# Row statistics of a state-space layer's input gathered into three groups, and a square root's Newton steps moved by one slot

### What does this kernel compute?

```python
def _layernorm(x, axis=-1, eps=1e-05):
    m = jnp.mean(x, axis=axis, keepdims=True)
    v = jnp.var(x, axis=axis, keepdims=True)
    return (x - m) / jnp.sqrt(v + eps)
...
            zxbcdt = x @ W_in.T
            ...
            xBC = _causal_conv_silu(xBC, conv_w)
            ...
            y = (Yd + Yoff).reshape(Bsz, L, H, P) + D[None, None, :, None] * xs
            y = y.reshape(Bsz, L, HID)
            yz = y * (z * jax.nn.sigmoid(z))
            yn = yz * jax.lax.rsqrt(jnp.mean(yz * yz, axis=-1, keepdims=True) + EPS) * norm_w
            return yn @ W_out.T
...
    x = x + _L0_attn_ref(_layernorm(x, axis=-1), ...)    # the state-space layer ("mixer")
    x = x + _L0_xattn_ref(_layernorm(x, axis=-1), ctx_512, ctx_512)
    x = x + _L0_ffn_ref(_layernorm(x, axis=-1), ...)     # mixture of experts, top 2 of 8
```

### What does the change do?

The statistics of a batch (`row_stats`: `bn_stats` of two tiles, `bn_aggr`, epsilon, guess) stood in slot -12 of that batch's own count, followed in the same slot by POOL's Newton steps. Now each tile's `bn_stats` is a piece of its own, and tiles are grouped 0-1, 2-3 and 4-15. The first group stands where it stood. The second takes slots -13 and -12, its guess stands in slot -11 and its Newton steps in slot -10. The third takes one tile in each of the slots -11 to 0 (slot 0 is the first group of heads of batch 0), its guess stands in slot 1 and its Newton steps, on 12 columns at once, in slot 2. Behind that no batch has statistics of its own. Apart from this, `rms_newton`, the Newton steps of the output's scale, stands one slot after `rms`, and `x_add` moves from slot 14 to slot 15.

```diff
@@ -42,6 +42,7 @@
 ITEMS = [(kh, par, t, quad) for kh in range(2) for par in range(2) for t in range(TPB) for quad in range(4)]
 ODD = [(quad + par) % 2 for kh, par, t, quad in ITEMS]
 LEAD = 5
+NORMED = [(0, 2, -44), (2, 4, -13), (4, 16, -11)]
 ROUTED = [(3, 0, 8), (6, 8, 14), (7, 14, 16)]
 
 
@@ -133,14 +134,21 @@
         put(f + 12, ("rstat", b, c, hf))
         if hf == 1:
             tile = b * TPB + c
-            put(f + 12, ("rms", tile), ("rms_newton", tile))
+            put(f + 12, ("rms", tile))
+            put(f + 13, ("rms_newton", tile))
             for part in range(4):
                 put(f + 9 + part, ("out", tile, part))
-            put(f + 14, ("x_add", tile))
+            put(f + 15, ("x_add", tile))
+
+    for g, (first, end, at) in enumerate(NORMED):
+        for tile in range(first, end):
+            put(at + (tile - first) * (g > 0), ("bn", tile))
+        done_at = at + (end - first) * (g > 0)
+        put(done_at, ("stats", g))
+        put(done_at + (g > 0), ("newton", g))
 
     for b in range(NB):
         r = PER_B * (b - 1)
-        put(r - 12, ("stats", b), ("newton", b))
         put(r - 6, ("xn", b, 0))
         put(r - 3, ("xn_turn", b, 0))
         put(r - 2, ("xn_copy", b, 0), ("xn", b, 1))
@@ -322,7 +330,9 @@
             expand = sb(st, "expand", [NH, NCZ // 2, P])
             ones = sb(st, "ones", [P, 1])
             xn = sb(st, "xn", [P, DIM])
-            stats = sb(st, "stats", [P, 24])
+            bn = sb(st, "bn", [P, NT, 6])
+            mv = sb(st, "mv", [P, NT, 2])
+            rows = sb(st, "rows", [P, 3, NT])
             rstats = sb(st, "rstats", [P, 4])
             xnT = [sb(st, f"xnT{i}", [P, KD, L]) for i in range(2)]
             conv = [sb(st, f"conv{i}", [P, 2, L]) for i in range(2)]
@@ -452,17 +462,6 @@
         by_gpsimd = [n for n, (c, t) in enumerate(PLACED) if t % 3 == 2]
         by_vector = [n for n, (c, t) in enumerate(PLACED) if t % 3 != 2]
 
-        def normalise(e, out_, tile, s, t):
-            return e.tensor_scalar(out_, x_sb[:, tile, :], s[:, 12 + 2 * t:13 + 2 * t], s[:, 18 + t:19 + t], ALU.subtract, ALU.mult)
-
-        def row_stats(e, own, b, s):
-            for t in range(TPB):
-                e.bn_stats(s[:, 6 * t:6 * t + 6], x_sb[:, b * TPB + t, :]) if t < TPB - 1 else own.settle(e.bn_stats(s[:, 6 * t:6 * t + 6], x_sb[:, b * TPB + t, :]))
-            e.bn_aggr(s[:, 12:14], s[:, 0:6])
-            own.settle(e.bn_aggr(s[:, 14:16], s[:, 6:12]))
-            own.settle(e.tensor_scalar(s[:, 16:18], s[:, 12:16].rearrange("p (t c) -> p t c", c=2)[:, :, 1], LN_EPS, None, ALU.add))
-            return root_guess(e, own, s[:, 16:18], s[:, 18:20], s[:, 20:22])
-
         def root_guess(e, own, v, y, tmp):
             own.settle(e.tensor_scalar(tmp.bitcast(I32), v.bitcast(I32), 1, None, ALU.arith_shift_right))
             return e.tensor_scalar(y.bitcast(I32), tmp.bitcast(I32), -1.0, float(0x5F3759DF), ALU.mult, ALU.add)
@@ -476,6 +475,10 @@
                 if i < 2:
                     own.settle(m)
             return m
+
+        def variance_guess(e, own, mv, rows, ts):
+            own.settle(e.tensor_scalar(rows[:, 0, ts], mv[:, ts, 1], LN_EPS, None, ALU.add))
+            return root_guess(e, own, rows[:, 0, ts], rows[:, 1, ts], rows[:, 2, ts])
 
         def channels(e, ps, at, b, col, width):
             for k in range(KD):
@@ -684,17 +687,25 @@
 
         def vector_mixer(e, own):
             for stage, *key in MIXER:
-                if stage == "stats":
-                    b, = key
-                    if b < 2:
-                        e.wait_ge(load_x[b], 16)
-                    row_stats(e, own, b, stats).then_inc(piece_done[stage], 1)
+                if stage == "bn":
+                    tile, = key
+                    if tile in (0, TPB):
+                        e.wait_ge(load_x[tile // TPB], 16)
+                    e.bn_stats(bn[:, tile, :], x_sb[:, tile, :]).then_inc(piece_done[stage], 1)
+                elif stage == "stats":
+                    first, end, _ = NORMED[key[0]]
+                    e.wait_ge(*done("bn", end - 1))
+                    for tile in range(first, end):
+                        m = e.bn_aggr(mv[:, tile, :], bn[:, tile, :])
+                    own.settle(m)
+                    variance_guess(e, own, mv, rows, slice(first, end)).then_inc(piece_done[stage], 1)
                 elif stage == "xn":
                     b, t = key
-                    e.wait_ge(*done("newton", b))
+                    tile = b * TPB + t
+                    e.wait_ge(*done("newton", min(b, 2)))
                     if b or t:
                         e.wait_ge(*done("xn_turn", b - 1 + t, 1 - t))
-                    normalise(e, xn[:, :], b * TPB + t, stats, t).then_inc(piece_done[stage], 1)
+                    e.tensor_scalar(xn[:, :], x_sb[:, tile, :], mv[:, tile, 0:1], rows[:, 1, tile:tile + 1], ALU.subtract, ALU.mult).then_inc(piece_done[stage], 1)
                 elif stage == "constants":
                     e.wait_ge(load_const, 16 * 11)
                     e.memset(ones[:, :], 1.0)
@@ -845,8 +856,9 @@
         def gpsimd_mixer(e, own):
             for stage, *key in MIXER:
                 if stage == "newton":
+                    first, end, _ = NORMED[key[0]]
                     e.wait_ge(*done("stats", *key))
-                    root_newton(e, own, stats[:, 16:18], stats[:, 18:20], stats[:, 20:22]).then_inc(piece_done[stage], 1)
+                    root_newton(e, own, rows[:, 0, first:end], rows[:, 1, first:end], rows[:, 2, first:end]).then_inc(piece_done[stage], 1)
                 elif stage == "scale_out":
                     e.wait_ge(load_const, 16 * 11)
                     e.wait_ge(load_w["out"], 16)
...
```

More of the change, by code:

```diff
@@ L1057, in scalar_attention @@
                     e.activation(weight[:, first:end, :], weight[:, first:end, :], ACT.Exp).then_inc(piece_done[stage], 1)
-        def variance_guess(e, own, mv, rows, ts):
-            own.settle(e.tensor_scalar(rows[:, 0, ts], mv[:, ts, 1], LN_EPS, None, ALU.add))
-            return root_guess(e, own, rows[:, 0, ts], rows[:, 1, ts], rows[:, 2, ts])
         def vector_attention(e, own):
```

### Where does the old version spend its time?

The page is one execution under the profiler, slowest core; times in us unless marked ns, Lnnn a source line. Parts: engine busy times, 40 slices in busy tenths (PEclk is TensorE's granted clock), DMA queues, the critical chain, the costliest instruction groups (busy, mean ns, idle before and its releaser), DMA issues.

```text
span 1639.4 us, 22753 instructions
## 1 busy us (share of the span) xinstructions
PE 1451.1 (89%) x7700; PEld 772.8 (47%) x7700; DVE 872.3 (53%) x1742; ACT 743.3 (45%) x1387; POOL 586.1 (36%) x912
## 2 busy tenths in 40 slices
PE   5889899898989899984689888886499999999997
PEld 4556565565656566642233333322444444444443
DVE  5767777767677777654676777753501111111111
ACT  2656566666656666662175665654011111111111
POOL 2355554646454554564022323213211222222221
PEclk9989999999999999986586877867599999999999
DMA  9000000000000000000200000000334433442422
GB/s 313 6 8 1 8 1 8 1 1 8 1 8 1 8 1 8 1 1 8 85 5 17 18 18 17 14 14 26 135 99 126 109 71 116 129 118 54 124 52 26
DMA packets 34512, 72.49 MB, mean 44 GB/s; under 512 B 12768, under 2 KB 17120, under 8 KB 33248
## 3 DMA queue, kind: packets, MB, share of 16 engines
q1 hardware_dynamic: 24464, 47.77, 8.3%
q0 software_dynamic: 8736, 20.45, 6.8%
q10 hardware_dynamic: 1200, 2.82, 0.5%
HBM read 148.49 MB, written 19.92 MB: 103 GB/s over the span
## 4 chain that ended last, share of the span: by engine, by line
PE 72%; DVE 13%; POOL 4%; issue 4%; ACT 3%; DMA 3%; SPq 1%; POOLq 0%; DVEq 0%; ACTq 0%
PE work_ps L482 13%; PE gate_ps L1328 8%; PE up_ps L1328 8%; PE down_ps L1316 8%; PE work_ps L558 8%; PE pv_ps L975 4%; PE decay_ps L568 4%; DVE conv L759 3%; PE work_ps L580 3%; PE turn_ps L487 3%; PE max_ps L948 3%; PE score_ps L964 2%; DVE maxes L1106 2%; PE mturn_ps L487 2%; PE work_ps L487 1%
## 5 line engine op out<-in xcount | busy, mean ns | idle before, releaser
L482 PE MATMUL work_ps<-xnT,w_in 128*128 128x256 f32 (+1 forms) x1216 | 304.3, 395 | 0.8 <-ACT xnT L592 0.8
L482 PEld LDWEIGHTS work_ps<-xnT,w_in 128*128 128x128 f32 (+1 forms) x1216 | 221.9, 191 | 67.1 <-issue 38.1
L683 POOL TENSOR_TENSOR mix<-decay,cbm 128x512 f32<-128x512 f32 x128 | 181.8, 1422 | 169.4 <-ACT decay L678 169.2
L1106 DVE TENSOR_REDUCE maxes<-max_ps 128x2 f32<-128x512 f32 x256 | 170.4, 686 | 85.5 <-PE max_ps L948 82.7
L1031 ACT ACTIVATE prob<-score_ps 128x512 f32<-128x512 f32 x256 | 146.2, 603 | 117.7 <-PE score_ps L964 116.6
L674 ACT ACTIVATE decay<-decay_ps 128x512 f32<-128x512 f32 x256 | 152.1, 594 | 99.8 <-PE decay_ps L568 77.0
L1458 POOL DMA_INDIRECT out_dram<-y_out,ids x39 | 61.8, 1586 | 337.4 <-DVE y_out L1427 258.5
L759 DVE SCALAR_TENSOR_TENSOR conv<-raw,conv_w,conv 128x256 f32<-128x256 f32 x240 | 168.2, 705 | 7.3 <-ACT conv L634 1.6
L1434 DVE TENSOR_TENSOR act<-gelu,up_ps 128x512 f32<-128x512 f32 x39 | 26.8, 688 | 269.8 <-PE up_ps L1328 269.8
L678 ACT ACTIVATE decay<-decay 128x512 f32<-128x512 f32 x256 | 161.4, 631 | 3.3
L683 DVE TENSOR_TENSOR mix<-decay,cbm 128x512 f32<-128x512 f32 x128 | 107.0, 837 | 101.5 <-PE work_ps L580 82.5
(11 more groups left out here) (247 smaller groups left out, 1986.3 us busy)
## 6 DMA issues: line engine op xcount, KB each, us to landing
w_e<-c_experts_dram SPq DMA_DIRECT2D x39, 3072.0 KB
normed_tokens<-r_xn SPq DMA_DIRECT2D x17, 256.0 KB, 3.1
out_dram<-x_sb SPq DMA_DIRECT2D x17, 256.0 KB, 3.2
x_sb<-x_dram SPq DMA_DIRECT2D x1, 3584.0 KB, 25.6
w_in<-c_w_inT_dram ACTq DMA_DIRECT2D x1, 2560.0 KB, 11.9
w_in<-c_w_inT_dram SPq DMA_DIRECT2D x1, 2048.0 KB, 11.8
w_out<-c_w_outT_dram SPq DMA_DIRECT2D x1, 2048.0 KB, 16.8
xbc<-c_select_dram SPq DMA_DIRECT2D x2, 512.0 KB, 11.6
```

The lines of the kernel that those rows point to most:

```text
L482: m = e.matmul(ps[0:width, at:at + L], w_in[:, k, col:col + width], xnT[b % 2][:, k, :], start=(k == 0), stop=(k == KD - 1))
L683: return e.tensor_tensor(four(mix[s % 5]), four(decay[s % 4]), cb, ALU.mult)
L1106: e.reduce_max(maxes[b % 2][:, t, first:first + 2], max_ps[n % 2][:, :].rearrange("p (h t) -> p h t", h=2), AX.X).then_inc(piece_done[stag ...
```

### How fast was the old version?

| | |
|---|---|
| time, median of 3 runs | 1635.72 us (1633.84 to 1637.11) |
| profiled execution, its own time | 1641.24 us |
| span in its profile | 1639.4 us |
| mean granted TensorE clock | 0.895 |
| PE busy | 1451.1 us (89%) |
| DVE busy | 872.3 us (53%) |
| ACT busy | 743.3 us (45%) |
| POOL busy | 586.1 us (36%) |
| chain that ended last, by engine | PE 72%, DVE 13%, POOL 4%, issue 4%, ACT 3%, DMA 3% |

### What was expected?

PE was taken to set the pace in the mixer's middle, DVE and ACT at the start. The sum was 1635.7 - 43 (middle) + 9 (start) = 1602 us, with a range of 1590 to 1618.

### Faster or slower?

Change in run time: -1.7%.

| | before | after |
|---|---|---|
| median time | 1634.78 us (4 runs, 1632.54 to 1637.11) | 1607.61 us (4 runs, 1604.62 to 1609.54) |
| ratio after to before | | 0.9832, 95% interval 0.9809 to 0.9856 |
| profiled execution: own time, span | 1641.24, 1639.4 us | 1604.62, 1602.8 us |
| mean granted TensorE clock | 0.895 | 0.906 |
| POOL busy, instructions | 586.1 us, x912 | 561.5 us, x852 |

The kernel is 27.2 us faster by the medians (1.7%). The two profiled executions differ by 36.6 us, since the one of before was slower than its median and the one of after the fastest of its four. Executions of one kernel also differ: the attention stage, from the last x_add to the last sweep for maxima, took 341.1 us before and 341.2 after, and 336.2 to 345.2 over all traces of this study.

A forecast was written before the change was run, and what follows sets the result against it.

The forecast's parts named there:

- The six stalls behind POOL's Newton steps: Mixer's middle, batches 2 to 7: PE's six waits for POOL's mix, 32.6 us in all, go away.
- DVE's share: Around the six stalls DVE is densely loaded, so it keeps 5 us of the gain as shorter waits.
- The size of the middle: Mixer's middle: 32.6 us of waits plus 6 x 2.5 us of clock, 47.6, less DVE's 5, leaves 43 us gained.
- The start: Added work at the start costs 9 us: 6 for twelve more bn_stats tiles, 3 for aggregates and POOL's Newton steps.
- The second part of the change: Later rms_newton and x_add cost zero: PE has no wait for them; their output bank is held a slot longer.
- The way to the other side: Mixer: DVE's convolutions about as late as POOL, stalls only change releaser, ending at 1643 us; chance of slower 0.04.

### Why the prediction came out right, and which of its terms were mis-sized

The prediction was 1602 us (1590 to 1618) and the time is 1607.61 us, with a ratio to before of 0.9832 (0.9809 to 0.9856).

**The main cause** is that in each of batches 2 to 7 one patch, in which DVE is busy without a pause, lost both the statistics on DVE (2.2 us) and the 12 Newton instructions on POOL that stood ahead of a mix (6.0 us). PE had idled 5.52 us there and had then run about 5.5 us of matmuls at the lower clock level; now it idles 1.44 us and keeps its clock. The batch period fell from 88.8 to 82.7 us.

**The six stalls behind POOL's Newton steps.** The prediction said that PE's waits for POOL's mix (32.6 us) come from Newton steps that wait for DVE's guess and stand ahead of the mix, and that they go. That held. With the second part of the change alone (rms_newton and x_add one slot later) the kernel took 1636.62 us and kept 32.5 us of these waits; with the grouped statistics alone it took 1603.80 us. With nothing changed but the number of Newton steps, one for three, it took 1606.18 us and its batch period was 83.3 us.

**DVE's share.** The step that was sized wrongly is the prediction's sentence that DVE is densely loaded around the stalls, so that it keeps 5 us of the gain as shorter waits. PE's waits for ACT, and through it for DVE's taps (the multiply-adds of the convolution), rose from 2.4 to 11.1 us, so 8.7 us were kept. More hangs on DVE than such a remainder says. With the input's Newton steps moved behind one mix and everything else as before, the kernel took 1618.39 us, a batch 85.5 us: just over half of the gain. With the statistics put back on DVE alone, in the changed kernel, it took 1635.98 us and a batch 88.7 us, so by the median the whole gain was gone. The parts do not add. Shortening the Newton steps nearly suffices, and yet DVE's 2.2 us alone undo everything. Two things that the traces show lie behind this. One is when POOL's mixes run. Six of DVE's taps took 4.74 us with two mixes of POOL beside them and 2.95 us without. With one Newton step for three, POOL reaches its mix after the taps, which take 1.51 and 1.52 us for three; with the statistics on DVE and no Newton steps, one of its mixes runs beside three of the taps, which then take 2.41 us. The other is the clock. In the changed kernel, with 1.44 us of idling in the patch, it stayed at 1.00 in every batch; with the statistics on DVE, idling of 1.18 and 1.55 us was followed by about 10 us at 0.50. That kernel's batch, 6.0 us longer than the changed kernel's, has 1.24 us more of idling and 4.78 us more in which PE is busy with the same matmuls. Why the clock falls after some short gaps and not after others was not settled.

**The size of the middle.** The prediction expected 32.6 us of waits and 15 us of clock (2.5 us a batch) to go, less the 5 us kept back, and came to 43 us. Measured by the batch period it is 6 x 6.1 = 36.6 us. Between one batch of each kernel, PE's idle time fell from 5.34 to 1.28 us and its busy time, for the same 549 matmuls, from 83.50 to 81.43 us. So the clock gave 2.07 us a batch, 12.4 us in six, and not 15; the waits gave 4.06 us a batch, 24.4 us in six, where 32.6 - 5 = 27.6 had been expected. The profiled execution of before shows 43 us for the middle, but that agreement is luck: its first batch period was 85.8 us where that of the kernel with rms_newton and x_add alone moved, otherwise the same there, was 81.8, since behind its first stall the clock stayed at 0.50 for 13.65 us instead of 6.8. The steady periods are the better measure.

**The start.** The prediction charged 9 us, 6 for twelve more tiles of statistics and 3 for aggregates and Newton steps. The first heads came at 73.24 us instead of 67.93, 5.3 us later, so the charge was 3.7 us too high. PE's longest wait there grew from 7.6 us (for ACT) to 11.1 us (for DVE's normalised rows). Besides the twelve tiles there is a wait that the prediction did not see. The second group's statistics moved one slot forward, ahead of the arrival of their data. In the changed kernel, by the timeline of DVE:

```profile
40.40 0.69 DVE L694 BATCH_NORM_STATS2 bn<-x_sb 128x6 f32<-128x512 f32 x1 [1.93 <-DMA x_sb<-x_dram]
```

The wide Newton steps in slot 2 did not stall PE's heads; POOL ended them at 70.0 us and its first mix followed at once.

**The second part of the change.** It was put at zero and measured at zero: with it alone the ratio to before was 1.0001 (0.9971 to 1.0031). POOL's idling for the output's scale fell from 85.9 to 26.0 us there, and nothing waited for it.

**The sum.** With the measured terms it is 1634.8 - 36.6 + 5.3 = 1603.5 us, close to the 1602 that was forecast, but partly by luck: 6.4 us too much in the middle and 3.7 us too much at the start have opposite signs. The median is 4 us above the sum, and the kernel with the grouped statistics alone, whose batches are as long, is at 1603.80. Executions of one kernel are that far apart (1604.62 to 1609.54 us for the changed one), and over all traces of this study the attention stage alone, which the change does not touch, differs by 9 us.

**The way to the other side** was that DVE is about as late as POOL, so that the waits only change their releaser. The releaser did change, to ACT and through it to DVE, but with 11.1 us instead of 32.6. How near this rival was is shown by the 2.2 us of DVE's work that bring back the old time, mostly by way of the clock.

### What carries over to other kernels?

Before a helper's small steps are weighed by their busy time, look at what stands behind them on their engine: 12 instructions of 0.2 to 0.7 us each on an engine that is 36% busy held up a mix and with it PE. After such a stall is taken away, look at the next engine in the same patch: here 2.2 us more of DVE's work were enough to lose the gain. And take the price of an idle stretch of PE from the matmuls behind it as well as from the gap.

### What did the runs show of the hardware?

- **Short waits of PE can cost more by the clock than by themselves.** With the statistics put back on DVE, gaps of 1.18 and 1.55 us, with one group of heads between them, were followed by about 10 us at 0.50 of the full clock. With the input's Newton steps a slot later, nearly the same gaps (1.02 and 1.54 us) were followed by about 3.4 us of it (four matmuls in 3.30 us for 1.98). The gaps alone do not decide: in the first patch of the kernel with the statistics on DVE, gaps of 1.02 and 1.50 us were followed by none, and with one Newton step for three, gaps of 1.13 and 0.36 us were followed by about 3.4 us once in six batches. Why they differ was not settled.
- **The clock can stay low while PE is busy.** In the profiled execution of before, it stayed at 0.50 for 13.65 us behind the first stall, and PE was busy in 13.18 of them; behind the later stalls it did so for 6.8 us.
- **DVE and POOL slow each other.** Six taps of DVE, which read both operands from SBUF, took 4.74 us with two mixes of POOL beside them and 2.95 without; a mix on DVE took 1.76 for 0.69 us. A mix of POOL took 1.44 us beside the taps and 1.27 us beside DVE's statistics, which have one input. The add of `yz`, one operand of which is in PSUM, took 0.67 to 0.69 us in all these traces, with a mix of POOL beside it or without. The Trainium skill, SBUF — State Buffer, in the section Who interferes with whom, says that a DVE instruction with two SBUF inputs contends with a GpSimd instruction that reads SBUF, and that one with at most one such input outside the 2-port modes does not; the traces agree with both.
- **Work added to POOL made the kernel faster.** Six times 12 spare instructions took the changed kernel from 1607.61 to 1596.76 us, and a batch from 82.7 to 81.2 us; the trace shows them holding POOL's mixes away from DVE's taps.
